# Perceiver attention in a fused two-layer block: key tiles in groups of two, four probability buffers, and the last value group and the next projections in another order

**Profile.** How to read it: one execution, slowest core, us unless ns; L and a number is a source line. 1 busy time by engine, 2 the same in 40 slices (tenths; PEclk the granted TensorE clock), 3 DMA queues, 4 the chain that set the end, 5 groups by cost and what they waited for, 6 DMA issues and landing times.

```text
span 1053.1 us, 13154 instructions
## 1 busy us (share of the span) xinstructions
PE 855.0 (81%) x4098; PEld 587.3 (56%) x4098; DVE 752.4 (71%) x2073; ACT 438.5 (42%) x844; POOL 312.7 (30%) x355
## 2 busy tenths in 40 slices
PE   3899999999999998769993879869683534999990
PEld 2653576357436643657772446557462433888880
DVE  6688788798889768474544458587868986767665
ACT  1456455645653665342331322322221103676760
POOL 1100010012001100375544881121303326666640
PEclk9899998999999999788997789989796755999995
DMA  7000000000000000337984510000000051465627
GB/s 239 21 1 20 1 21 21 21 1 21 21 0 1 1 21 1 119 147 217 288 232 132 186 51 1 0 1 21 0 21 0 15 185 39 152 211 180 214 73 254
DMA packets 47924, 82.89 MB, mean 79 GB/s; under 512 B 5776, under 2 KB 36496, under 8 KB 47600
## 3 DMA queue, kind: packets, MB, share of 16 engines
q1 hardware_dynamic: 39664, 60.15, 16.7%
q0 software_dynamic: 7760, 20.85, 7.0%
q10 hardware_dynamic: 432, 1.05, 0.3%
HBM read 60.14 MB, written 21.89 MB: 78 GB/s over the span
## 4 chain that ended last, share of the span: by engine, by line
PE 58%; DVE 30%; issue 4%; DMA 3%; ACT 2%; POOL 2%; DVEq 0%; SPq 0%; ACTq 0%; POOLq 0%
PE acc_psum L561 7%; PE ring_psum L550 5%; PE ring_psum L901 4%; PE ring_psum L519 4%; PE ring_psum L551 3%; PE ring_psum L920 3%; PE ring_psum L770 3%; PE ring_psum L789 3%; PE ring_psum L504 2%; PE ring_psum L726 2%; PE acc_psum L726 2%; DVE rden L1603 2%; DVE st L1479 2%; DVE psums L1597 2%; PE ring_psum L799 2%
## 5 line engine op out<-in xcount | busy, mean ns | idle before, releaser
L1597 DVE TENSOR_TENSOR psums<-psums,probs 128x1024 f32<-128x1024 f32 x88 | 107.7, 1224 | 37.9 <-ACT probs L1230 31.6
L1230 ACT ACTIVATE probs<-ring_psum,mbias,rkey 128x512 f32<-128x512 f32 x128 | 92.9, 776 | 59.2 <-PE ring_psum L551 50.0
L561 PE MATMUL acc_psum<-probs,vals 128*64 128x512 f32 x384 | 102.2, 625 | 0.0
L550 PE MATMUL ring_psum<-qhi,kstack 128*128 128x512 f32 x192 | 89.0, 463 | 8.8 <-DVE rden L1603 8.1
L550 PEld LDWEIGHTS ring_psum<-qhi,kstack 128*128 128x128 f32 x192 | 38.3, 200 | 73.6 <-issue 56.3
L551 PE MATMUL ring_psum<-qlo,kstack 128*128 128x512 f32 x192 | 79.4, 413 | 0.0
L1073 POOL TENSOR_SCALAR rowhot<-iota,rrow 128x128 f16<-128x128 f32 x24 | 14.0, 605 | 198.0 <-DVE rtile L1675 198.0
L770 PE MATMUL ring_psum<-ctx_t,uT 128*128 128x512 f32 x100 | 53.2, 676 | 7.3 <-ACT uT L1194 6.2
L1097 POOL DMA_INDIRECT xg<-h_rows,source x47 | 44.7, 951 | 37.4 <-PE ring_psum L718 33.0
L1230 ACT ACTIVATE probs<-ring_psum,lbias,rkey 128x512 f32<-128x512 f32 x64 | 44.8, 780 | 25.6 <-PE ring_psum L551 17.0
L1370 ACT ACTIVATE cprob<-ring_psum,cmax 128x512 f32<-128x512 f32 x25 | 17.0, 683 | 90.0 <-DVE cmax L1817 90.0
(11 more groups left out here) (372 smaller groups left out, 2014.7 us busy)
## 6 DMA issues: line engine op xcount, KB each, us to landing
w<-in_w SPq DMA_DIRECT2D x32, 512.0 KB, 5.2
y_rows<-ysb SPq DMA_DIRECT2D x47, 128.0 KB, 4.5
ctx_in<-in_ctx SPq DMA_DIRECT2D x8, 512.0 KB, 3.9
e_gu<-in_e_gu SPq DMA_DIRECT2D x1, 4096.0 KB, 14.8
ctx_t<-in_ctxT SPq DMA_DIRECT2D x8, 512.0 KB, 5.8
ctx_n<-in_ctx SPq DMA_DIRECT2D x8, 512.0 KB, 5.9
y_choices<-zeros SPq DMA_DIRECT2D x1, 4096.0 KB, 16.6
y_both<-y_choices SPq DMA_DIRECT2D x16, 256.0 KB, 6.3
```

The source lines that it names most:

```text
L550: pe.matmul(bank, kstack[:, hh, j * P:(j + 1) * P], qhi[:, hh, :], start=True, stop=False)
L561: last = pe.matmul(acc_psum[h * DH0:(h + 1) * DH0, m % 2, :], vals[:, j, (2 * p + h) * DH0:(2 * p + h + 1) * DH0], probs[:, n % 3, h, :], ...
L1230: act.activation(probs[:, n % 3, h, :], ring.bank(key), ACT.Exp, bias=lbias[:, :] if j < TB else mbias[:, b, j - TB:j - TB + 1], scale=rke ...
L1597: dve.tensor_tensor(dst, dst, src, ALU.add).then_inc(psums_added, 1)
```

**Old kernel.**

| what | value |
|---|---|
| median of 3 runs | 1053.46 us (1053.1 to 1057.73) |
| the profiled execution | 1053.1 us, its span 1053.1 us |
| TensorE busy | 855.0 us, 81% of the span |
| VectorE, ScalarE, GpSimd busy | 752.4, 438.5, 312.7 us |
| in 60 to 440 us (attention) | TensorE 357, VectorE 307, ScalarE 206 us busy of 380 |
| query projections of one batch (16 matmuls on two banks, 230.25) | 3.62 us |

**Reference program.**

```python
xn = layernorm(x, ln_x_g, ln_x_b)            # context, 4 batches x 1024 rows x 256
ln = layernorm(latents, ln_l_g, ln_l_b)      # latents, 4 batches x 512 rows x 256
q = ln @ W_q
kv = jnp.concatenate([xn @ W_kv, ln @ W_kv], axis=1)   # 1536 keys per batch
...                                          # 4 heads of 64
qn = rmsnorm(q, q_gamma) * SCALE
kn = rmsnorm(k, k_gamma)
sim = jnp.einsum('bhid,bhjd->bhij', qn, kn)  # masked on the context part
attn = jax.nn.softmax(sim.astype(jnp.float32), axis=-1).astype(sim.dtype)
out = jnp.einsum('bhij,bhjd->bhid', attn, v)
return out @ W_out + b_out
```

**Change tried.** TensorE now makes the scores of two key tiles and then the values of two older ones, also across the change from the first head pair to the second (`weigh_two`). `probs` has four buffers; the scratch tile `qsq` lies in the place of the fourth. The denominators of the first pair are taken one tile later (`j == 4`). At the end of a batch, transposes and key projections come first, then the last two value tiles and the denominators, then the query and value projections of the next batch (`project_rows`), then the output projection. The programs of ScalarE and VectorE keep their order.

```diff
--- before.py
+++ after.py
@@ -40,6 +40,7 @@
 GATHER_AHEAD = 2
 NXG1 = GATHER_AHEAD * RT1
 NYG = 4
+NPROB = 4
 NT_DVE = 11
 RSQRT_SEED = float(0x5F3759DF)
 BIG = 1e30
@@ -202,7 +203,6 @@
         ksq = place(at, "ksq", [P, NPAIR, S])
         rkey = place(at, "rkey", [P, 2, KT0, H0])
         qn = place(at, "qn", [P, TB, D])
-        qsq = place(at, "qsq", [P, TB, D])
         ssq = place(at, "ssq", [P, TB * H0])
         rq = place(at, "rq", [P, TB * H0])
         qdup = place(at, "qdup", [P, TB * H0, 2, DH0])
@@ -212,7 +212,9 @@
         gbound = place(at, "gbound", [P, DH0 + 2])
         mbias = place(at, "mbias", [P, B, CTB])
         lbias = place(at, "lbias", [P, 1])
-        probs = place(at, "probs", [P, 3, 2, S])
+        probs_at = at[0]
+        probs = place(at, "probs", [P, NPROB, 2, S])
+        qsq = nc.alloc_sbuf_tensor_at("qsq", [P, TB, D], F32, offset=probs_at + (NPROB - 1) * 2 * S * 4)
         psums = place(at, "psums", [P, 2, 2 * S])
         rden = place(at, "rden", [P, S])
         attnT = place(at, "attnT", [P, NPAIR, S])
@@ -559,9 +561,16 @@
                 for h in range(2):
                     ring.wait_evacuated(pe, ("s", b, p, j, h))
                     last = pe.matmul(acc_psum[h * DH0:(h + 1) * DH0, m % 2, :],
-                                     vals[:, j, (2 * p + h) * DH0:(2 * p + h + 1) * DH0], probs[:, n % 3, h, :],
+                                     vals[:, j, (2 * p + h) * DH0:(2 * p + h + 1) * DH0], probs[:, n % NPROB, h, :],
                                      start=(j == 0), stop=(j == KT0 - 1), skip_group_check=True)
                 last.then_inc(pv_done, 1)
+
+            def weigh_two(b, p, j):
+
+                if j < 0:
+                    p, j = p - 1, KT0 + j
+                weigh(b, p, j)
+                weigh(b, p, j + 1)
 
             def denominators(b, p):
                 m = b * NPAIR + p
@@ -646,8 +655,7 @@
                 g = 3 * b
                 if b == 0:
                     project_keys(g)
-                project_rows(g)
-                if b == 0:
+                    project_rows(g)
                     transposes(g + 1)
                 transposes(g + 2)
                 key_squares(g)
@@ -659,26 +667,28 @@
                     transposes(g + 3)
                 key_squares(g + 2)
                 for p in range(NPAIR):
-                    for j in range(KT0):
+                    for j in range(0, KT0, 2):
                         scores(b, p, j)
-                        if j >= 2:
-                            weigh(b, p, j - 2)
+                        scores(b, p, j + 1)
+                        if j or p:
+                            weigh_two(b, p, j - 2)
                         if j == 6 and p == 0 and b:
                             if b == 1:
                                 pe.wait_ge(wb_loaded, 48)
                             expert_norm_transposes(b - 1)
                         if j == 8 and p == 0 and b:
                             router(b - 1)
-                        if j == 3 and p == 1:
+                        if j == 4 and p == 1:
                             denominators(b, 0)
                         if j == 10 and p == 1 and b:
                             ranks(b - 1)
-                    weigh(b, p, KT0 - 2)
-                    weigh(b, p, KT0 - 1)
-                denominators(b, 1)
                 if b + 1 < B:
                     transposes(g + 4)
                     project_keys(g + 3)
+                weigh_two(b, 1, KT0 - 2)
+                denominators(b, 1)
+                if b + 1 < B:
+                    project_rows(g + 3)
                 else:
 
                     shared_step(0)
@@ -1219,15 +1229,15 @@
 
             def exps(b, p, j):
                 n = step(b, p, j)
-                if n >= 3:
-                    act.wait_ge(pv_done, n - 2)
-                    act.wait_ge(psums_added, n - 2)
+                if n >= NPROB:
+                    act.wait_ge(pv_done, n - NPROB + 1)
+                    act.wait_ge(psums_added, n - NPROB + 1)
                 if p == 0 and j % TB == 0:
                     act.wait_ge(rkey_ready, 3 * b + j // TB + 1)
                 for h in range(2):
                     key = ("s", b, p, j, h)
                     ring.wait_done(act, key)
-                    act.activation(probs[:, n % 3, h, :], ring.bank(key), ACT.Exp,
+                    act.activation(probs[:, n % NPROB, h, :], ring.bank(key), ACT.Exp,
                                    bias=lbias[:, :] if j < TB else mbias[:, b, j - TB:j - TB + 1],
                                    scale=rkey[:, b % 2, j, 2 * p + h:2 * p + h + 1]).then_inc(ring.evacuated(key), 1)
 
@@ -1589,7 +1599,7 @@
                         ring.wait_done(dve, ("den",) + divmod(m - 2, NPAIR))
                 else:
                     dve.wait_ge(psums_added, n)
-                src = probs[:, n % 3, :, :].rearrange("p h q -> p (h q)")
+                src = probs[:, n % NPROB, :, :].rearrange("p h q -> p (h q)")
                 dst = psums[:, m % 2, :]
                 if j == 0:
                     dve.tensor_copy(dst, src).then_inc(psums_added, 1)
```

**After the run.** Run time went up by 2.8%.

The changed kernel takes 1083.37 us (median of 4 runs, 1081.53 to 1085.69), the kernel before 1053.28 (median of 4, one run more than in the table above): the ratio is 1.0282, with a 95% interval of 1.0253 to 1.0311. It is slower by 30 us.

What follows compares the result with a forecast made beforehand. TensorE was taken to bound attention, busy 357 of 380 us, with VectorE close behind at 307. Stalls of +25 us and savings of -19 us gave +6 us, so 1059 us, range 1046 to 1068.

Steps and rivals of the forecast that it cites:

- First saving: TensorE in attention: fewer switches between value and score blocks save 3.2 us per batch, 12.8 us in all.
- Second saving: TensorE's scores: most of the 8.1 us of waiting for the reciprocal's bank goes, since denominators come four key tiles earlier.
- Their sum, 19 us: Attention: both savings remove 20.9 us at best, counted as 19 because VectorE has little slack in batches 1 and 2.
- The two stalls: TensorE at each of three batch changes: 3.1 us for the transposed x's bank, 6.5 us for the normalized context tile.
- the net forecast: Three batch changes: stalls less about 1.2 us of old waiting per change add 8.4 us each, 25 in all.
- The clock: TensorE's granted clock: the new stalls perhaps lower it a little; no size was given.
- The other side, 1044 us: TensorE's slow stretches after old waits vanish, VectorE follows, new stalls are partly absorbed later: 1044 us; faster was given 0.18.

**Why the prediction was wrong.**

The forecast was slower, 1059 us with a range of 1046 to 1068; the time is 1083. The direction held, the size did not.

- **Main cause of the measured outcome.** At the end of a batch TensorE's query and value projections were put ahead of its output projection. VectorE's program adds the attention output before it normalizes the next context tile, so that tile came late: TensorE waited 6.3 us for it at each of three changes of batch, and its clock fell to half in the wait and stayed there for 8 to 11 us of work. With VectorE's normalization alone moved ahead of that addition, the changed kernel took 1047.04 us instead of 1083.37. TensorE then waited 18.8 us less for the tile, and the same matmuls kept it busy for 16.5 us less (327.3 against 343.8), at a mean granted clock of 0.97 instead of 0.92.
- **First saving, the switches between values and scores: right in size.** It was read from first score matmuls of 0.43 us against 0.23 and from values at 1.01 us for four and 2.73 for twelve. Two key tiles took 3.90 us after, against 2 x 2.13: 0.36 us saved, where those terms say 0.35. The forecast counted ten returns to scores fewer per batch; the traces have nine (20 blocks of scores per batch before, 11 after), so that the terms give 12.0 us and not 12.8. With grouping and four buffers alone TensorE was busy 12.7 us less with the same matmuls (326.6 against 339.3).
- **Second saving, the wait for the bank of the reciprocal: right.** It was 8.1 us, and no such wait is in the trace after.
- **Their sum, 19 us: too high.** VectorE's small slack was named, and only 2 us were taken off for it. With grouping and buffers alone the kernel took 1043.54 us against 1053.69, 10.2 us less. The wait for VectorE's sums of probabilities before the denominators rose from 1.0 to 9.4 us, and 2.6 us of waiting for a tile of the experts' routing came new: 11 us where 2 were counted.
- **The two stalls: right in place and size.** Forecast were 3.1 us for the bank of the transposed x and about 6.5 for the normalized tile; the trace has 2.98 and 6.28, each three times. Against grouping alone that is 27.7 us of new waiting. But the moved transposes and key projections also hide 6.3 us of the new wait for the probability sums, so the direct cost is about 21, where the net forecast was 25. The 1.2 us per change that the forecast took off for old waits were those of batch 1 alone; the three changes had 1.6 us of them together (0.7 for the sums, 0.9 for the normalized attention).
- **The clock: the step that failed.** The prediction let the stalls lower the clock "a little" and gave it no term. The granted clock was 0.50 from 252 to 262 us, behind the 6.28 us wait, and transposes, squares and key projections took 10.7 us where they had taken 6.6. From the transposes that read the late tile to the next scores the three changes took 30.4, 29.6 and 27.0 us against 26.2, 25.2 and 21.7 before, 13.9 us more for the same work. From the first scores to the last denominators the changed kernel, against grouping alone, has 21.7 us more of idle time and is busy for 17.2 us more with the same matmuls: 13.5 of these lie in the stretches just named and about 3 behind the 2.98 us wait of batch 1. The page "TensorE: Matmul & The Clock Gate" of the Trainium skill, section "Part 1: The HAM clock gate", says that "the default state is throttled, and activity releases the throttle", with 1.2 GHz at rest and 2.4 GHz when busy. By that rule a stall can have a second part, slow work behind it, and the trace agrees: 0.50 while TensorE waited, and 0.98 to 1.00 from 262 us on.
- **The other side, 1044 us.** Its condition was that the old slow stretches vanish and that the new stalls are partly absorbed later. Neither came: behind the old wait of 1.8 us the clock was still 0.50, from 283 to 289 us, and the stretches behind the new stalls grew.

The sum again, from the traces, between the first scores and the last denominators: grouping takes off 12.7 us of busy time and adds 3.6 of idle time (8.1 for the reciprocal gone, the new waits come), so -9.1; the order adds 21.7 of idle time and 17.2 of slower execution. That is +29.8 us, against 30.1 between the medians and 28.4 between the two profiled executions.

The order by itself, on the kernel with one key tile at a time, cost 52 us (1105.39 us), 12 more than on the grouped one. About half of that is the 6.3 us of waiting for the probability sums that it could not hide there; the cause of the rest stays open.

**What to carry to other kernels.**

When a matmul engine's order changes, walk the program of the engine that feeds it as well: an instruction that waits for moved work holds back all that stands behind it, even if that needs nothing of it. Price a new idle stretch of TensorE with the slow clock that can follow it; here 6.3 us of waiting cost about 12, but three waits of 3.0 us gave back only 4.4 together. And when an edit bundles a gain and a loss, time the parts: grouping alone took 1043.54 us, and the bundle 1083.37.

**What the runs showed that was not expected.**

- After a 6.28 us wait the clock stayed at 0.50 for about 8 us of unbroken work, and for 10 to 11 us at the other two changes of batch, not only for the first matmuls.
- A wait's length alone did not settle the clock. The 2.98 us waits at the ends of batches 0 and 2 in the changed kernel left the 24 projection matmuls behind them at full speed (5.3 us); the same 2.98 us at the end of batch 1 came with 0.50 from about 235 us, and the 24 took 8.2 us. With the copy of the transposed x moved ahead as well, 1.42 us of waiting and then transposes and squares were followed by key projections of 5.38 us instead of 3.68. What decides between these cases was not tested.
- Half clock was in the kernel before too. Its old wait of 1.78 us for a normalized tile ended at 259 us with the clock still at 1.00. It fell at about 262.5 us, after transposes and the small matmuls of the squares (128x2), and TensorE, busy all the time, had half clock (0.50, the third number after the stretch):

```profile
263.00:265.00 2.00, 2.00 (x5) 0.50 0.00 0
```

- A wait that is removed can come back one step later: taking away three waits of 3.0 us for the transposed x gave 4.4 us in all, as VectorE's next results (the normalized tile and the keys) were then waited for, 5.6 us more than without it.
